# Attention with a mixture of experts: the main loop rebuilt by pairs of heads, the experts in plain float32

## The diff under test

The loop over units, partly a hardware loop, is replaced by a straight list of slots from -11 to 257. A slot takes one pair of heads: in slot `k` the maxima of pair `k + 11` and the exponentials of pair `k`, each by one instruction over two PSUM banks (128x1024). From pair 11 on the maxima always use banks 0 and 1, the exponentials banks 2 and 3. An expert block starts every 10 slots from slot 21: its hidden matmuls in slots 2, 4, 6, 8 after the start, its gelu (one instruction of 128x2048) in slot 11, its second product in slot 21, with plain float32 operands; the hidden values are the stationary side of the second product, so its rows come out by token. There is no split of weights, inputs or hidden values. The gated rows are scattered by indirect DMA to rows of tokens, and read again by plain DMA at slots 230 and 238; the silu is computed with a tanh. Key operands have three buffers instead of two.

```diff
+PAIRS = UNITS * 8
+LEAD = 11
+LAST = PAIRS + 2
+MOE_FIRST, MOE_STEP = 21, 10
+def max_bank(i):
+    return 2 * (i % 2) if i < LEAD else 0
 # ScalarE
-                    A.activation(probs[:, n % 8, :], ps[:, score_bank(st, n), :], ACT.Exp, scale=SCALE).then_inc(p_ready, 1)
+                n = gelu_at(k)
+                if n is not None:
+                    act.wait_ge(h_ready, 4 * (n + 1))
+                    h = h_f32[:, n % 2].rearrange("p f s -> p (f s)")
+                    A.activation(h, h, ACT.Gelu).then_inc(gelu_ready, 1)
                     A.activation(warm[:, 0:1], eps[:], ACT.Exp)
+                if has_pair(k):
+                    c, j = k // 2, 2 * (k % 2)
+                    act.wait_ge(st_psum, 2 * (k + 1))
+                    if k % 2 == 0 and c >= 2:
+                        act.wait_ge(pv_psum, c - 1)
+                    A.activation(probs[:, 4 * (c % 2) + j:4 * (c % 2) + j + 2, :], ps[:, 2:4, :], ACT.Exp, scale=SCALE)\
+                     .then_inc(p_ready, 1)
 # VectorE
-                    V.tensor_reduce(neg_max[:, st % 2, 4 * j + c:4 * j + c + 1], ps[:, max_bank(st, n), :],
-                                    AX.X, ALU.max, negate=True).then_inc(max_ready, 1)
+                    V.tensor_reduce(neg_max[:, u % 2, 4 * j + c:4 * j + c + 5:4], ps[:, bank:bank + 2, :], AX.X, ALU.max,
+                                    negate=True).then_inc(max_ready, 1)
 # TensorE
+            def scores(k):
...
+                    if i >= LEAD:
+                        pe.wait_ge(max_ready, i)
+                    elif i >= 2:
+                        pe.wait_ge(max_ready, i - 1)
+                if has_pair(k):
+                    if k % 8 == 0:
+                        pe.wait_ge(m_rows, 32 * (k // 8 + 1))
+                    if k >= 1:
+                        pe.wait_ge(p_ready, k)
+                if has_pair(i):
+                    u, c, j0 = pair_at(i)
+                    for j in (j0, j0 + 1):
+                        T.matmul(ps[:, max_bank(i) + j - j0, :], q_stack[:, u % 4, P * c:P * (c + 1)],
+                                 k_zero[:, u // 2 % 3, j, :], start=True, stop=True).then_inc(s_psum, 1)
+                if has_pair(k):
+                    u, c, j0 = pair_at(k)
+                    for j in (j0, j0 + 1):
+                        T.matmul(ps[:, 2 + j - j0, :], k_zero[:, u // 2 % 3, j, P * c:P * (c + 1)],
+                                 q_stack[:, u % 4, :], start=True, stop=True).then_inc(st_psum, 1)
...
-                        T.matmul(ps[:, 2 + f % 2, r], w_hi[:, h, w], x_hi[:, r], start=True, stop=False)
-                        T.matmul(ps[:, 2 + f % 2, r], w_hi[:, h, w], x_lo[:, r], start=False, stop=False)
-                        ins = T.matmul(ps[:, 2 + f % 2, r], w_lo[:, h, w], x_hi[:, r], start=False, stop=True)
+                    ins = T.matmul(ps[:, 6 + f % 2, r], w1[:, n % 2, h, P * f:P * (f + 1)], x_cols[:, r], start=True, stop=True)
...
+            def result(n):
...
+                for f in range(FT):
+                    for q in range(4):
+                        r = slice(P * q, P * (q + 1))
+                        ins = T.matmul(ps[:, 7, r], h_f32[:, n % 2, f, r], w2[:, n % 2, q // 2, P * f:P * (f + 1)],
+                                       start=(f == 0 and q == 0), stop=(f == FT - 1 and q == 3))
...
+            def slot(k):
+                scores(k)
+                u = unit_at(k, -3)
+                if u is not None:
+                    turn_maxima(u)
+                u = unit_at(k, 9)
+                if u is not None:
+                    turn_output(u)
+                n = block_at(k, 0)
+                if n is not None:
+                    turn_rows(n)
+                nf = hidden_at(k)
+                if nf is not None:
+                    hidden(*nf)
+                uc = sums_at(k)
+                if uc is not None:
+                    sums(*uc)
+                n = result_at(k)
+                if n is not None:
+                    result(n)
```

More of the change, by code:

```diff
@@ L53 @@
 FILLS = BATCH * SEQ // HS
-XW = DM + 1
+GATE, TOKEN = DM, DM + 1
+XW = DM + 2
+Y_ROWS = TOP * BATCH * SEQ + BS
 VW = DH + 1
@@ L86, in front_loop, with pair_at @@
         step(b, b, b // 2)
[L89 to L100, removed]
+def pair_at(i):
+    return i // 8, i % 8 // 2, 2 * (i % 2)
@@ L103, in has_unit, with has_pair, unit_at @@
 def has_unit(u):
     return 0 <= u < UNITS
[L107 to L126, removed]
+def has_pair(i):
+    return 0 <= i < PAIRS
+def unit_at(k, offset):
+    u = (k - offset) // 8
+    return u if (k - offset) % 8 == 0 and 0 <= u < UNITS else None
@@ new lines, in sums_at, with block_at, hidden_at, gelu_at @@
+def sums_at(k):
+    n = (k - 2) // 2
+    return (n // 4, n % 4) if k % 2 == 0 and 0 <= n < 4 * UNITS else None
+def block_at(k, offset):
+    n = (k - MOE_FIRST - offset) // MOE_STEP
+    return n if (k - MOE_FIRST - offset) % MOE_STEP == 0 and 0 <= n < BLOCKS else None
+def hidden_at(k):
+    for f in range(FT):
+        n = block_at(k, 2 + 2 * f)
+        if n is not None:
+            return n, f
+    return None
+def gelu_at(k):
+    return block_at(k, MOE_STEP + 1)
+def result_at(k):
+    if k == MOE_FIRST + MOE_STEP * (BLOCKS - 1) + MOE_STEP + 3:
+        return BLOCKS - 1
+    n = block_at(k, 2 * MOE_STEP + 1)
+    return n if n is not None and n < BLOCKS - 1 else None
@@ new lines, in first_part_at, with rows_part_at, second_part_at @@
+def first_part_at(k):
+    for n in range(BLOCKS):
+        t = MOE_FIRST + MOE_STEP * n - 5
+        if k == t - (t - 6) % 8:
+            return n
+    return None
+def rows_part_at(k):
+    for n in range(BLOCKS):
+        t = MOE_FIRST + MOE_STEP * n - 3
+        if k == t - (t - 6) % 8:
+            return n
+    return None
+def second_part_at(k):
+    for n in range(BLOCKS):
+        t = MOE_FIRST + MOE_STEP * n + 2
+        if k == t + (6 - t) % 8:
+            return n
+    return None
@@ L249, in build @@
         q_in = [sem(f"q_in{k}") for k in range(4)]
-        k_in = [sem("k_in0"), sem("k_in1")]
+        k_in = [sem(f"k_in{k}") for k in range(3)]
         s_psum, max_ready = sem("s_psum"), sem("max_ready")
@@ L327, in expert @@
             def expert(k):
[L328 to L337, removed]
+                return sp.value_load(expert_of[0:1, k:k + 1], min_val=0, max_val=EXPERTS - 1)
@@ new lines, in first_part @@
+            def first_part(n):
+                if n == 0:
+                    sp.wait_ge(experts_ready, 1)
+                if n >= 2:
+                    sp.wait_ge(h_ready, 4 * (n - 1))
+                for h in range(2):
+                    e = expert(2 * n + h)
+                    sp.dma_start(w1[:, n % 2, h], w_experts[bass.ds(e, 1)].rearrange("a p w -> p (a w)")[:, 0:FF])\
+                      .then_inc(w1_in[n % 2], 16)
+                    sp.dma_start(bias[:, n % 2, h, :], b1_experts[bass.ds(e, 1)].rearrange("a p w -> p (a w)"))\
+                      .then_inc(w1_in[n % 2], 16)
@@ L338, in load_block, with rows_part @@
+            def rows_part(n):
+                if n == 0:
                     for k in range(2):
                         sp.wait_ge(scattered[k], 16 * TILES)
[L340 to L376, removed]
-                        if st >= 2:
-                            sp.wait_ge(st_psum, t * 16)
-                        load_keys((st + 2) // 2, half(2))
-                def maxima_rows():
-                    if has_unit(st):
-                        sp.wait_ge(m_ready, t + 1)
-                        for row, part in ((24, m_hi), (25, m_lo)):
-                            sp.dma_start(q_stack[row:P:32, st % 4, :].bitcast(F32),
-                                         part[:].bitcast(F32)).then_inc(m_rows, 16)
-                if no_block(st):
-                    maxima_rows()
-                    block()
-                else:
-                    block()
-                    maxima_rows()
-                keys()
@@ new lines, in rows_part, with second_part @@
+                if n >= 4:
+                    sp.wait_ge(y_gated, n - 3)
+                sp.dma_start(x_rows[:, n % 4].rearrange("p (h q) d -> p h (q d)", h=2), x_slot_blocks[n])\
+                  .then_inc(rows_in[n % 4], 16)
+            def second_part(n):
+                if n >= 2:
+                    sp.wait_ge(y_ready, n - 1)
+                for h in range(2):
+                    e = expert(2 * n + h)
+                    sp.dma_start(w2[:, n % 2, h], w_experts[bass.ds(e, 1)].rearrange("a p w -> p (a w)")[:, FF:])\
+                      .then_inc(w2_in[n % 2], 16)
+                    sp.dma_start(b2_rows[:, n % 2, h, :],
+                                 b2_experts[bass.ds(e, 1)].rearrange("a d -> (a d)").partition_broadcast(P))\
+                      .then_inc(w2_in[n % 2], 16)
@@ new lines, in maxima_rows @@
+            def maxima_rows(u):
+                sp.wait_ge(m_ready, u + 1)
+                for row, part in ((24, m_hi), (25, m_lo)):
```

(184 more changed lines are left out.)

531 lines of the change are left out of this document (109 added, 422 removed).

## What the kernel has to compute

```python
xn = layernorm(x)                                  # (8, 512, 128)
q, k, v = xn @ Wq, xn @ Wk, xn @ Wv
probs = softmax(q4 @ k4.T * scale)                 # 16 heads of 8, keys and values shared by 2 heads
a_dot = probs @ v4
a_mem = (elu(q) @ memory) / (elu(q) @ memory_norm)
s = a_dot * (1 - w) + a_mem * w                    # w = sigmoid(memory_weight)
e0, e1 = top_2(xn @ router_w.T); g0, g1 = softmax(their logits)
expert(e) = gelu(xn @ w1[e].T + b1[e]) @ w2[e].T + b2[e]
g = silu(g0 * expert(e0) + g1 * expert(e1))
out = x + s * g
```

## Baseline

| | before |
|---|---|
| median of 3 runs | 700.56 us (698.99, 700.56, 702.5) |
| span of the profiled execution | 699.5 us |
| TensorE busy | 621.1 us (89%), granted clock 0.958 |
| VectorE busy | 552.3 us (79%) |
| ScalarE busy | 476.9 us (68%) |
| GpSimd busy | 385.4 us (55%) |

### Profiler output for the unedited kernel

One profiled execution on the slowest core, in us unless ns is written; L12 is line 12 of the kernel. 1 busy time (PEld: TensorE's weight loads), 2 busy tenths in 40 slices (PEclk: granted clock), 3 DMA queues, 4 the chain that ended last, 5 costly groups with the idle time before them and its releaser, 6 DMA issues.

```text
span 699.5 us, 12292 instructions
## 1 busy us (share of the span) xinstructions
PE 621.1 (89%) x3524; PEld 376.5 (54%) x3524; DVE 552.3 (79%) x1114; ACT 476.9 (68%) x930; POOL 385.4 (55%) x284
## 2 busy tenths in 40 slices
PE   0846589997999999999999999999999999999945
PEld 0723344445666666666666666666666644444412
DVE  5686688765888888888888888888888878888816
ACT  4625316664878788877878887787888756666664
POOL 4427757535355664445566444556654427778840
PEclk9969859998999999999999999999999999999987
DMA  8927642223373133433323333332333012234213
GB/s 245 238 59 217 172 139 69 63 90 100 113 211 92 56 95 101 116 104 97 90 57 94 99 115 104 97 95 63 93 92 116 29 38 77 77 51 60 36 23 120
DMA packets 59371, 70.02 MB, mean 100 GB/s; under 512 B 14528, under 2 KB 43456, under 8 KB 59328
## 3 DMA queue, kind: packets, MB, share of 16 engines
q1 hardware_dynamic: 51648, 61.07, 30.5%
q0 software_dynamic: 7680, 8.43, 5.7%
HBM read 45.28 MB, written 23.67 MB: 99 GB/s over the span
## 4 chain that ended last, share of the span: by engine, by line
PE 57%; DVE 14%; POOL 12%; issue 6%; DMA 5%; SPq 3%; ACT 1%; DVEq 0%; POOLq 0%; ACTq 0%
PE ps L925 13%; PE ps L913 11%; POOL xs L487 11%; PE ps L937 10%; DVE neg_max L739 5%; PE ps L953 3%; PE ps L971 3%; PE ps L972 3%; PE ps L973 3%; PE ps L954 3%; PE ps L955 3%; DMA k_rows<-k_split 2%; DVE att L777 1%; PE ps L1077 1%; PE ps L1072 1%
## 5 line engine op out<-in xcount | busy, mean ns | idle before, releaser
L739 DVE TENSOR_REDUCE neg_max<-ps 128x1 f32<-128x512 f32 x512 | 333.5, 684 | 74.2 <-PE ps L925 73.6
L563 ACT ACTIVATE probs<-ps 128x512 f32<-128x512 f32 x512 | 277.6, 604 | 151.6 <-PE ps L913 150.7
L925 PE MATMUL ps<-k_zero,q_stack 128*128 128x512 f32 x512 | 218.0, 439 | 11.8 <-DVE neg_max L739 9.5
L913 PE MATMUL ps<-q_stack,k_zero 128*128 128x512 f32 x512 | 209.6, 429 | 15.5 <-ACT probs L563 10.3
L476 POOL TENSOR_TENSOR h_lo<-scratch,h_hi 128x512 fp32r<-128x512 f32 x40 | 51.7, 1292 | 175.5 <-DVE h_hi L801 175.5
L913 PEld LDWEIGHTS ps<-q_stack,k_zero 128*128 128x128 f32 x512 | 97.9, 192 | 91.3 <-ACT probs L563 73.1
L925 PEld LDWEIGHTS ps<-k_zero,q_stack 128*128 128x128 f32 x512 | 98.9, 195 | 76.5 <-DVE neg_max L739 60.6
L937 PE MATMUL ps<-probs,v_pair 128*32 128x512 f32 x1024 | 136.9, 607 | 0.7 <-ACT probs L563 0.7
L472 POOL TENSOR_TENSOR w_lo<-scratch,w_hi 128x1024 fp32r<-128x1024 f32 x40 | 95.5, 2387 | 3.1
L487 POOL DMA_INDIRECT xs<-y_slots,slots x64 | 80.1, 1252 | 20.5 <-issue 18.8
L469 POOL TENSOR_TENSOR w_hi<-scratch,consts 128x1024 fp32r<-128x1024 f32 x40 | 76.7, 1918 | 21.5 <-DMA scratch<-x_slots 18.6
(11 more groups left out here) (113 smaller groups left out, 692.6 us busy)
## 6 DMA issues: line engine op xcount, KB each, us to landing
scratch<-in_w_experts SPq DMA_DIRECT2D x40, 512.0 KB, 3.6
x_slots<-q_stack SPq DMA_DIRECT2D x20, 258.0 KB, 7.4
scratch<-x_slots SPq DMA_DIRECT2D x20, 258.0 KB, 4.5
y_slots<-scratch SPq DMA_DIRECT2D x20, 256.0 KB, 2.2
q_stack<-q_rows SPq DMA_DIRECT2D x128, 36.0 KB
q_rows<-q_split SPq DMA_DIRECT2D x16, 256.0 KB
xs<-in_x SPq DMA_DIRECT2D x8, 256.0 KB, 5.0
k_rows<-k_split SPq DMA_DIRECT2D x16, 128.0 KB
```

Of the source, the lines that this page charges most:

```text
L563: A.activation(probs[:, n % 8, :], ps[:, score_bank(st, n), :], ACT.Exp, scale=SCALE).then_inc(p_ready, 1)
L739: V.tensor_reduce(neg_max[:, st % 2, 4 * j + c:4 * j + c + 1], ps[:, max_bank(st, n), :], AX.X, ALU.max, negate=True).then_inc(max_ready, 1)
L913: T.matmul(ps[:, score_bank(st, n), :], k_zero[:, (st // 2) % 2, j, P * c:P * (c + 1)], q_stack[:, st % 4, :], start=True, stop=True).then ...
L925: T.matmul(ps[:, max_bank(st, n), :], q_stack[:, st % 4, P * c:P * (c + 1)], k_zero[:, (st // 2) % 2, j, :], start=True, stop=True).then_i ...
```

## Timing with the edit

Slower: a run takes 16.4% more time than it did.

| | before | after |
|---|---|---|
| median | 700.66 us | 815.55 us (815.02 to 818.06) |
| span of the profiled execution | 699.5 us | 816.2 us |
| TensorE busy, granted clock | 621.1 us, 0.958 | 655.6 us, 0.959 |
| VectorE busy | 552.3 us | 486.3 us |
| ScalarE busy | 476.9 us | 425.9 us |

The changed kernel takes 1.164 times as long (95% interval 1.1605 to 1.1672), some 115 us more. The prediction had the direction, and its 767 us was 49 us short: the time lies above its range. Three engines work less than before and TensorE 35 us more, at the same mean granted clock. What grew is the time in which they wait for each other.

A forecast was written before the change was run, and what follows sets the result against it. Lost overlap makes each slot a chain of matmuls, pair exponential and release, with TensorE waiting on the slot before. Front 103, slots 581, heavy slots 75 and end 8 sum to 767 us, range 735 to 808.

The forecast's parts named there:

- the front: Stretch ahead of the loop: lead and front were to stay near 103 us.
- what sets the loop: Loop slots: TensorE waits for the previous slot's reduce and exponential; the reduce, about 1.2 us, starts earlier and fits inside.
- The heavy slot: One slot in ten, with gelu, sums and second product: 1.03 + 1.0 + 4.0 = 6.0 us, 3.75 more than others.
- the size of the slot: Loop slot as a chain of matmuls, exponential of a pair and release: 2.25 us.
- The 1.22 us from the slot's first matmul to its exponential: Start of a slot's chain: 0.33 + 0.23 + 0.23 for the matmuls, 0.43 to the exponential.
- the exponential over two banks: ScalarE in each slot: a pair lies between one (0.60) and two (about 1.05), taken at 0.95 us.
- its release: End of each slot's chain, from the exponential to the next matmul: 0.08 us.
- 258 slots: Number of slots in the loop, at 2.25 us each: 581 us.
- The end, put at 8 us: Stretch at the end of the kernel, now without its wait for gathers: about 8 us.
- 75 for heavy ones: Loop slots with gelu and second product: 20 blocks at 3.75 us extra each add 75 us.

## Afterwards

### Why the prediction had the direction right and the size too small

**The main cause.** The changed kernel took 815.6 us instead of 700.7 because each slot became a closed chain: two banks for the maxima and two for the exponentials, each pair read by one instruction, and all four matmuls of a slot held back until both reads of the slot before had ended. A slot without experts takes 2.37 us, eight of them 18.9 us, where the kernel before took 14.0 us for the same eight pairs. With the pairing alone undone (one instruction and one wait for each head, all else as changed) it took 715.1 us, so that this accounts for 100 of the 115 us. With pairs kept, but the probability matmuls put first and each kind of matmul behind its own wait, it took 755.8 us, so that the common wait and its order make 60 of these 100. The second cause is the order of the front: with the clearing of buffers and SyncE's loads reordered it took 804.6 us, 11 less. With both it took 701.6 us, 1.001 times the kernel before (0.9993 to 1.0028).

**Right: what sets the loop.** The prediction said that TensorE waits for the reduce and for the exponential of the slot before and that the exponential, not the reduce, closes the chain. The trace shows just that: the reduce ends 0.26 us before the exponential, and the next matmul starts 0.14 us after the latter. With the probability matmuls put first, each kind behind its own wait, the exponential started 0.77 us after the slot's first matmul instead of 1.20, with the same work.

**The heavy slot: right in size, by luck in its reason.** One slot in ten, in which the gelu with two table loads stands ahead of the exponential and TensorE has the second expert product, was put at 6.0 us, 3.75 above the others; it measured 6.14 with 3.77. The prediction added it up on TensorE, from the sums over `probs` and the second product. With three quarters of that product left out the slot still took 6.14 us and the kernel 822.5 us: on ScalarE a copy of 0.58 us, the gelu with its two table loads (1.28 + 1.91 + 1.28 us) and a short instruction end last. That the number came out is luck, as the two sides are nearly equal: the one slot with the product and no gelu took 5.68 us.

**Wrong: the size of the slot.** This is the first step that failed. The prediction's term was 2.25 us, measured 2.37. The 1.22 us from the slot's first matmul to its exponential were right (1.20), the exponential over two banks was taken at 0.95 us and took 1.02, its release (from its end to the next matmul) was taken at 0.08, with no row behind it, and took 0.14 or 0.15. In the last 11 slots, which have no maxima, so that the first matmul waits for the exponential alone, the release takes 0.04 us; that the second wait makes the difference was not tested by itself. Some 0.12 us over 258 slots is 31 us. The exponential could be read ahead: two single exponentials back to back took about 1.05 us in the kernel before, and a pair costs nearly the same. The Trainium skill, page "ScalarE: Activation LUTs", section "What ACT_TABLE_LOAD costs", gives 186 ns and 0.833 ns for each element where scale and bias are immediate; for 1024 elements an estimate by it is 1039 ns, and the trace agrees with 1023.

**Wrong: the front.** This is the second. The prediction left the time ahead of the loop "near 103 us", but the first exponential came at 120.4 us, 17 more. Two orders in the change were passed over: GpSimd waits 5.8 us for weights before it clears the buffers on which the norms depend, and SyncE, whose list runs in order, has 32 loads for later units ahead of the one small transfer that TensorE waits for (7.99 us). With both put right the first exponential came 10.5 us sooner; one of the buffers is also half as large again, and clearing it takes 5.22 us instead of 3.51. The end, put at 8 us, took 12.3; why is open.

The profiled execution took 816.2 us, 49 more than predicted: the front has 17 of them, the end 4, and the stretch from the first to the last exponential 28 (683.5 us, where 581 for slots and 75 for heavy ones had been added up). The larger slot alone would make about 30 there. Errors that the prediction did not see nearly cancel beside it. Five slots of 3.2 to 3.9 us at a granted clock near 0.5 (three at the start of the loop, two behind the first gelu) add about 6, and the slot with the last block's product 3. The last 11 slots, which take about 1.85 us, give back 6, and so does the count: from the first exponential to the last there are 255 steps, not 258.

**What cost nothing in sum.** Plain float32 is not cheaper on TensorE than the split into high and low parts. The three float32r matmuls of 256 columns follow each other like this (timeline of TensorE, the kernel before):

```profile
409.12 0.28 PE L954 MATMUL ps<-x_lo,w_hi 128*128 128x256 f32 x1
409.23 0.28 PE L955 MATMUL ps<-x_hi,w_lo 128*128 128x256 f32 x1
```

That is 0.12 us for 256 columns, by an estimate 0.06 for 128; the 16 plain float32 matmuls of 128 columns of a second product took 3.84 us, 0.24 each, about four times as much, in place of three. The Trainium skill, page "FP8 and Floating Point Precision", section "TensorE Precision Notes", says that true float32 goes through the array in four passes, and this trace agrees with a factor of about four. What the change saves is work of the other engines (VectorE 66 us less busy, of which the joined reduces make 20, and GpSimd 162 us), and that did not shorten the kernel: with one instruction for each head and the front reordered, and all else as changed, the time was as before. In the kernel with pairs a block adds only 3.8 us (five units with four blocks take 109.8 us, five without 94.5), next to 6.4 before; but with the pairing undone it adds 6.1 again. Most of that seeming gain was thus expert work that went into time in which TensorE waited anyway.

### What to carry to other kernels

Before two instructions are joined into one over two PSUM banks, count the banks: if the wider instruction takes all the banks of its kind, filling and reading no longer overlap. Where all matmuls wait for both readers besides, a step costs the sum of matmuls, read and release (here 1.20 + 1.02 + 0.14 us) instead of the longest of them. Here the joined instructions saved 4 to 7% of the busy time of what they replaced (313.3 us instead of 327.9 on VectorE, 261.8 instead of 279.9 on ScalarE) and cost 100 of 700 us. Where the banks can't be doubled, give each kind of matmul its own wait, and put those first whose reader ends last: here that was the exponential, though the reduce takes longer (1.23 us against 1.02), and the two together gained 60 us. And look through the list of an in-order DMA queue for the one small transfer that something waits for.

### What the runs showed of the hardware that was not expected

A pause of TensorE can cost more than its own length. With three quarters of each second product left out, TensorE was idle for 2.88 us in a heavy slot. The granted clock of the 3 us from 455.5 us on, behind this pause, was 0.58, close to the lower of its two levels (1.2 of 2.4 GHz), where the stretch ahead of the pause had 1.00; the two matmuls that followed took 1.19 us together instead of 0.70. It was 1.00 again from 461.5 us on. Slots over 2.5 us followed on nine of the 20 gelu slots there. The kernel with less work was thus not faster but 7 us above the changed kernel. The changed kernel shows the same once, behind its first gelu slot, which has no second product: TensorE was busy for 0.35 us of the 4 from 200 us on, the granted clock of the 5 us after that was 0.50, and two slots took 3.23 and 3.71 us. The Trainium skill, page "TensorE: Matmul & The Clock Gate", section "What's actually happening", describes the slow clock as the default from which activity releases the engine, and this trace agrees with it as far as the fall and the return go.
